# Attention units of a causal stage in another order, and row maxima paced by the deadlines of all later units

### What does this kernel compute?

```python
def _L3_attn_ref(x, Wq, bq, Wk, bk, Wv, bv, Wo, bo):
    B, T, C = x.shape
    H = N_HEADS            # 16
    D = C // H             # 8
    q = (x @ Wq.T + bq).reshape(B, T, H, D)
    k = (x @ Wk.T + bk).reshape(B, T, H, D)
    v = (x @ Wv.T + bv).reshape(B, T, H, D)
    sin, cos = build_rope_cache(T, D)
    q = apply_rope(q, sin, cos)
    k = apply_rope(k, sin, cos)
    scores = jnp.einsum('bqhd,bkhd->bhqk', q, k) / math.sqrt(D)
    causal = jnp.tril(jnp.ones((T, T), dtype=bool))
    scores = jnp.where(causal[None, None], scores, -jnp.inf)
    probs = jax.nn.softmax(scores, axis=-1)
    out = jnp.einsum('bhqk,bkhd->bqhd', probs, v).reshape(B, T, C)
    return out @ Wo.T + bo
...
x = x + 0.5 * _L3_ffn_ref(...)      # a 16-head attention without a mask, then experts
x = x + _L3_attn_ref(...)           # the causal one
x = x + 0.5 * _L3_ffn_ref(...)
```

### Which lines change?

The causal stage lists its units in another order: first (0, 0), then all four groups with chunk 1, all four with chunk 2, all four with chunk 3, and last the three other units with chunk 0. Before, the chunks rose in one group and fell in the next: 0, 1, 2, 3, 3, 2, 1, 0, and this once more. The second edit is in the plan of all four stages: the deadlines of all units to come are queued at the first pair, where before only those of the next two units were.

```diff
@@ HeadsPlan.__init__ @@
         self.causal = causal
         self.units = [(g, NC - 1 - k if g % 2 else k) for g in range(NG) for k in range(NC)]
+        if causal:
+            self.units = [(0, 0)] + [(g, k) for k in range(1, NC) for g in range(NG)] + [(g, 0) for g in range(1, NG)]
         self.steps, self.slots, self.tiles, self.exps = [], 0, 0, 0
@@ HeadsPlan.lay_out @@
                 for pp in range(2):
-                    while reached < min(u + 2, len(units) - 1):
+                    while reached < len(units) - 1:
                         reached += 1
                         pending += self.maxima(reached)
                         queued.append((starts[reached] - self.LEAD, total + len(pending)))
```

### Where does the old version spend its time?

The page is one execution under the profiler, slowest core; times in us unless marked ns, Lnnn a source line. Parts: engine busy times, 40 slices in busy tenths (PEclk is TensorE's granted clock), DMA queues, the critical chain, the costliest instruction groups (busy, mean ns, idle before and its releaser), DMA issues.

```text
span 3979.6 us, 72173 instructions
## 1 busy us (share of the span) xinstructions
PE 3539.2 (89%) x29276; PEld 1451.9 (36%) x29276; DVE 3017.5 (76%) x6604; ACT 2283.5 (57%) x2646; POOL 145.5 (4%) x397
## 2 busy tenths in 40 slices
PE   5889889879999996799999988499997899999886
PEld 3756756612222224122222254222224222222362
DVE  5255535689999954799999656697874999999547
ACT  2222232238888882388888822158575488888721
POOL 0000000110000000100000000200001000000000
PEclk8889889869999998699999989689898799999988
DMA  0010520130000001300000000400002100000000
GB/s 29 2 51 1 113 47 1 28 96 2 2 2 2 2 2 50 96 2 2 2 2 2 2 22 1 117 2 3 2 2 77 42 2 2 2 2 2 23 1 11
DMA packets 32732, 84.57 MB, mean 21 GB/s; under 512 B 10096, under 2 KB 25232, under 8 KB 26000
## 3 DMA queue, kind: packets, MB, share of 16 engines
q1 hardware_dynamic: 32256, 78.17, 7.3%
q10 hardware_dynamic: 144, 1.79, 0.1%
HBM read 65.24 MB, written 14.70 MB: 20 GB/s over the span
## 4 chain that ended last, share of the span: by engine, by line
PE 46%; DVE 44%; ACT 4%; issue 2%; DMA 2%; SPq 1%; POOL 1%; ACTq 0%; DVEq 0%; POOLq 0%
DVE pm L2004 37%; PE ps L1939 10%; PE ps L1906 6%; PE ps L1924 4%; PE ps L964 3%; PE ps L967 3%; PE ps L2228 3%; PE ps L1043 3%; PE ps L2204 3%; ACT arena L1963 2%; SPq L1352 1%; PE ps L1227 1%; PE ps L763 1%; DVE XN L298 1%; PE ps L1593 1%
## 5 line engine op out<-in xcount | busy, mean ns | idle before, releaser
L2004 DVE TENSOR_REDUCE pm<-ps 128x1 f32<-128x512 f32 x3456 | 2099.6, 679 | 103.9 <-PE ps L1906 99.2
L1963 ACT ACTIVATE arena<-ps 128x1024 f32<-128x1024 f32 (+3 forms) x1856 | 1851.0, 1002 | 489.1 <-PE ps L1924 342.8
L1906 PE MATMUL ps<-arena 64*128 64x512 bf16 (+2 forms) x3712 | 1296.2, 399 | 63.4 <-DMA arena<-parts_dram 39.5
L1939 PE MATMUL ps<-arena,VA 128*16 128x256 f32 (+1 forms) x14592 | 1142.0, 385 | 44.1 <-ACT EV L1983 25.5
L1924 PE MATMUL ps<-arena 64*128 64x512 bf16 (+1 forms) x3712 | 1054.8, 380 | 27.4 <-DMA arena<-m_dram 26.0
L1906 PEld LDWEIGHTS ps<-arena 64*128 64x128 bf16 x3712 | 331.0, 93 | 1132.3 <-DVE pm L2004 890.8
L1939 PEld LDWEIGHTS ps<-arena,VA 128*16 128x16 f32 x14592 | 240.7, 94 | 533.4 <-ACT arena L1963 422.6
L1924 PEld LDWEIGHTS ps<-arena 64*128 64x128 bf16 x3712 | 196.2, 94 | 125.1 <-issue 83.9
L983 ACT ACTIVATE EV<-ps 128x512 f32<-128x512 f32 x128 | 76.3, 598 | 203.5 <-PE ps L964 203.5
L995 DVE TENSOR_TENSOR arena<-EV,ps 128x512 f32<-128x512 f32 x128 | 87.8, 686 | 125.5 <-PE ps L967 120.9
L964 PE MATMUL ps<-XNT,arena 128*128 128x512 f32 x304 | 161.5, 614 | 2.3 <-DVE arena L1271 1.5
(11 more groups left out here) (269 smaller groups left out, 2663.6 us busy)
## 6 DMA issues: line engine op xcount, KB each, us to landing
arena<-parts_dram SPq DMA_DIRECT2D x192, 128.0 KB, 2.9
parts_dram<-parts SPq DMA_DIRECT2D x32, 384.0 KB, 3.0
arena<-k_dram SPq DMA_DIRECT2D x20, 528.0 KB, 11.1
arena<-in_pad SPq DMA_DIRECT2D x16, 512.0 KB, 7.8
parts<-k_dram SPq DMA_DIRECT2D x8, 528.0 KB, 6.3
arena<-in_w SPq DMA_DIRECT2D x4, 1024.0 KB, 5.9
early<-in_late SPq DMA_DIRECT2D x1, 2184.5 KB, 9.3
VA<-k_dram SPq DMA_DIRECT2D x4, 528.0 KB, 7.1
```

The lines of the kernel that those rows point to most:

```text
L1906: ins = e.matmul(bank[:, 0:w], QR[half(par), q, 2 * g + pp, qt * P:(qt + 1) * P], KT[half(par), kc, 2 * g + pp, 0:w], start=True, stop=True)
L1939: ins = e.matmul(c.bank(4)[32 * hh:32 * hh + VW, a:b], c.VA[:, j, GH * g + hh, :], self.PB[:, (first + hh) % self.PBS, a:b], start=j == 0 ...
L1963: e.activation(self.PB[:, s:s + 2, offs[0]:CH], c.bank(t % 4, 2).rearrange("p (a t) -> p a t", a=2)[:, :, offs[0]:CH], ACT.Exp, scale=self ...
L2004: e.tensor_reduce(top, bank, AX, ALU.max).then_inc(self.emptied_v.sem, 1)
```

### How fast was the old version?

| what | value |
|---|---|
| median of three runs | 3977.75 us (3977.45 to 3983.65) |
| the profiled execution's own time | 3981.41 us |
| its span in the profile | 3979.6 us |
| TensorE (PE) busy | 3539.2 us, 89% |
| VectorE (DVE) busy | 3017.5 us, 76% |
| ScalarE (ACT) busy | 2283.5 us, 57% |
| full-width row maxima (L2004), all four attention stages | 3456 of 679 ns, 2099.6 us busy |
| mean granted TensorE clock | 0.922 |

### What was predicted before the run?

The prediction took VectorE and TensorE as alternating limits in the causal stage. Of 58 us VectorE idle time, 34 us at the end and 7 us of new waits remain, so 17 us are gained: 3961 us, range 3946 to 3977.

### What happened to the run time?

The kernel after takes 3956.46 us (median of four runs, 3952.78 to 3958.6); before took 3979.38 us beside it. The forecast was 3961 us, with 3946 to 3977.

What follows compares the result with a forecast made beforehand.

Steps and rivals of the forecast that it cites:

- the gain lies in the causal stage alone: The three non-causal attention stages keep their pace, since their equal units already ask for two maxima a step.
- VectorE and TensorE take turns as the limit: Causal stage: VectorE is full at three or four maxima a step; TensorE sets the pace at about one.
- 58 us of idle time in six windows: Causal stage before: VectorE idle time in five sparse windows and the half-clock window 2800:2820, 58 us together.
- 34 us at the end: End of the causal stage after: VectorE idles 19 us over 48 one-maximum steps, then some 15 us.
- 7 us of new small waits: Middle of the causal stage: two maxima a step nearly fill both engines, adding small waits of say 7 us.
- 17 us gained: Whole causal stage: 58 less 34 less 7 us of VectorE idle time, 17 us gained.
- 1.0 us a step: Causal stage: step length assumed for sparse steps; with a 0.61 us maximum, VectorE idles 0.39 us in each.
- three in the first 34: New causal plan: three maxima in each of the first 34 steps, then two up to step 255.
- part of the gain is the low clock, which followed the short units: Window 2800:2820, middle of the causal stage: half clock after short units, now moved away; part of the 17 us.
- 3.9 us in for that window: Half-clock window 2800:2820 of the causal stage: 3.9 us more VectorE idle time, counted in the 58 us.
- The way to the slower side: Causal start: four length-one units hold half clock some 35 steps, costing 35 us, about 3996 us; slower had chance 0.08.

### Why was the prediction right?

**The main cause.** The gain is VectorE idle time that vanished from the middle of the causal stage, because the row maxima are spread evenly over the steps (a step is one pair of scores and its exponential). The stage ended 22.3 us earlier, with VectorE busy 347 us both times and idle 96.3 us before and 74.5 us after. That count alone is the saved time seen on VectorE; the runs show the cause. With the old order of units and only the far deadlines queued, every step of the middle had two maxima and the kernel took 3958.1 us against 3981.5 us before: almost the whole gain without any reordering. With the new order alone it took 3959.3 us. The two edits are two ways to nearly the same even pace, and their gains don't add. The low clock of the middle is a smaller part, 3.7 us as measured below.

**That the gain lies in the causal stage alone** was right. The plans of the three other attention stages are identical, and the time behind the stage changed by 0.5 us.

**That VectorE and TensorE take turns as the limit** was right, and it is why evenness pays. A step with one maximum takes 1.13 us, and TensorE is busy 44.6 of 46 us there. With two it takes 1.25 us, both engines nearly full. With three it takes 1.77 us, set by VectorE, busy 19.5 of 20 us in such a window. One step of three and one of one cost 0.4 us more than two steps of two. The kernel before had 49 steps with at most one maximum in the middle, so an estimate by this price is 20 us, and with the clock's 3.7 us some 24 against the 22.3 us gained. A run that kept the old pace but moved the two shortest units from the middle to the end had 25 of the 49 left. It stood 9.1 us above the run with none, 0.37 us a step.

**The sum: 58 us of idle time in six windows, less 34 us at the end, less 7 us of new small waits, 17 us gained.** Right in mechanism, and mis-sized in its terms. The forecast took 19 to 21 steps in 20 us, 1.0 us a step, from the count of all ScalarE instructions; the exponentials alone are 41 in 46.5 us. So VectorE idles 0.54 us in a step with one maximum (22.1 us over 41), not 0.39, and the last 80 us of the stage idle 45.8 us, not 34. The end cancels almost wholly: from 2920 us to the end of the stage VectorE idled 46.65 us before and 46.90 after. The six windows left out 2720:2740 and 2780:2800, which idled 12.8 us more. So in 2720:2840 idle time fell from 36.4 to 9.8 us, 26.6 us, where the forecast's windows there had 21.4 less 7, or 14.4. Small losses took 4.8 us back elsewhere: 2.9 ahead of 2720, 1.6 in 2840:2920 and 0.3 at the end. What is left is 21.8 us, where the forecast had 17; that it came as near owes something to errors that offset each other. Its reading of the plan was a little off too: the first step takes all 32 maxima of the second unit and the next 36 take three each, where it had three in the first 34. No term of the sum hung on that.

**That part of the gain is the low clock, which followed the short units.** Half of this step held. The low clock is part of the gain: with the old plan and the score products of two units doubled, the clock stayed at 1.00 from 2795 to 2825 us, and the 11 steps of the burst there took 26.2 us instead of 29.9. The forecast had put 3.9 us in for that window. The whole kernel took 3979.5 us against 3982.3 us, a ratio of 0.9996 (0.9987 to 1.0006); a change as small as that is seen in the steps and not in the total. In 2795:2825 VectorE idled 30 - 23.6 = 6.4 us before, which bounds what a full clock could give, and 2.8 us with the clock kept. What failed is the reason. With far deadlines and the short units left in the middle, the clock stayed at 1.00, so the two shortest units, which stood side by side there, don't bring it down by themselves. What went with the fall of before is the burst of four and five maxima a step. But with the short pair moved to the end it still fell for a moment, to 0.66 in 2780:2785, in steps of at most three maxima, so what sets it off stays open. Of the 14.2 us won by moving the short pair away, the prices give 24 x 0.4 = 10 us to the sparse steps that went with it and some 3.7 us to the clock; that is an estimate, and no run takes the burst away alone.

**The way to the slower side, light units in a row holding TensorE at half clock for 35 steps,** didn't happen. It also had the order wrong: behind the first unit the change puts four units with chunk 1, which are 64 steps and twice as long as the shortest. After the change the clock fell only briefly, to 0.65 in 2605:2610 and to 0.50 in 2630:2635. Even with all four shortest units first, which is what the forecast described, it was 1.00 from 2600 us on, and the kernel took 3962.1 us.

### What carries over to other kernels?

Where two engines take turns as the limit, sum the idle time of the one with fixed work over the whole stage. It shows how much evening out can give, and windows chosen by eye miss some. Measure the length of a step by counting one line's instructions, as an engine's count mixes in other work: here that was the difference between 1.0 and 1.13 us, and between 0.39 and 0.54 us of idle time. A producer that looks only two units ahead paces itself by the nearest deadline. Either look at all deadlines, or order the units so that near deadlines resemble the mean; one of the two was enough here. A stretch at half clock can be worth no more than what its limiting engine idles there, so read that before counting on it.

### What did the hardware show unasked?

The granted clock fell to half right after a stretch in which TensorE was still busy 4.24 of 5 us at full clock (2790:2795), with gaps of at most 0.6 us before its weight loads. With products doubled that nobody needed, it stayed at full. The clock's two levels, 1.2 and 2.4 GHz, are those that the Trainium skill names in "TensorE: Matmul & The Clock Gate", under "What's actually happening". The same page of the Trainium skill says, under "A second HAM failure mode: psum-queue depth-cycling", that small idle gaps of TensorE between groups of matmuls, as PSUM banks are cycled, can bring the clock down. The trace is in line with it, as the maxima rotate through three banks that VectorE must empty, but it doesn't show that this was the cause: they rotate so in the dense window 2840:2860 as well, at 1.00. The throughput loss that the Trainium skill's page ties to it is small here: the steps of the low stretch took 3.7 us more than at full clock, since VectorE set the pace there, busy 23.6 of 30 us.
